# The first feed-forward's second products by features: split operands in three passes, and a turn back per group

### What does this kernel compute?

```python
x = x + tanh(g_xattn[0]) * window_attention(layernorm(x), ctx)
x = x + tanh(g_ffn[0])   * ffn0(layernorm(x))            # the change acts here
x = x + tanh(g_xattn[1]) * attention16(layernorm(x), ctx)
x = x + tanh(g_ffn[1])   * moe16(layernorm(x))

def ffn0(x):                                    # two routed experts (top 1) and a shared one
    masked = xf[None] * one_hot.T[:, :, None]
    h = relu(einsum('end,edh->enh', masked, w1) + b1[:, None, :])
    routed = (einsum('enh,ehd->end', h, w2) + b2[:, None, :]).sum(0)
    return routed + relu(xf @ sw1 + sb1) @ sw2 + sb2
```

### Which lines change?

The second products are made by features too: the second weights are the stationary operand and the hidden values move, in three passes of 128 x 512 with split operands. ScalarE, after rectifying, rounds each hidden buffer into a high part, and GpSimd subtracts to get the low part; both also split the second weights, in three pieces. A group's result then has features on the partitions, so ScalarE copies it out of PSUM and TensorE turns it back with four transposes, before VectorE's output step. GpSimd's constants for the expert gate move behind its 12th low part, its powers behind the 14th and the 17th. VectorE takes the maxima of attention step 2 ahead of the second group's output. The load of the second half of the expert weights waits for the last second product, since its place is used longer.

```diff
@@ -128,9 +128,9 @@
         w1s = [ups[:, k * 12:k * 12 + 12, :] for k in range(2)]
         we1s, we3s = ([ups[:, (2 * m + k) * (EC + 1):(2 * m + k + 1) * (EC + 1), :] for k in range(2)]
                       for m in range(2))
-        wvT = ups_raw[:, 24:32, :]
-
-        w2 = sb("w2", [P, 3 * FC, P])
+        wvT = v[:, GB - 1, :, :]
+        w2, w2l = both("w2", [P, 3 * FC, P])
+        w2s = [ups[:, 24:36, :], w2l]
 
         w1raw, we1raw, we3raw = ups_raw[:, 12:24, :], ups_raw[:, 9:18, :], ups_raw[:, 27:36, :]
         turned_raw, turned = both("turned", [P, 12 * N])
@@ -152,7 +152,8 @@
         gd = sb("gd", [P, GB])
         m0 = sb("m0", [P, GB])
 
-        tiles = sb("tiles", [P, 8 * N])
+        tiles, tiles_r = both("tiles", [P, 8 * N])
+        spare = sb("spare", [P, 2 * N], fp32r)
         free = [tiles[:, k * N:(k + 1) * N] for k in range(8)]
         xT, krT = free[0:2], free[2:4]
         sm, p0 = ([t.rearrange("p (b n) -> p b n", b=GB) for t in free[k:k + 2]] for k in (4, 6))
@@ -164,6 +165,8 @@
         fT = [[pair(3 * g + k) for k in range(3)] for g in range(NG)]
 
         hraw = free[0:4]
+        hl = [tiles_r[:, k * N:(k + 1) * N] for k in range(4)]
+        hh = [t[:, k * N:(k + 1) * N] for t, k in ((tiles_r, 6), (tiles_r, 7), (spare, 0), (spare, 1))]
         gtmp = ctxT[:, 0:N].rearrange("p (b n) -> p b n", b=GB)
 
         cn = sb("cn", [P, B, P])
@@ -243,7 +246,8 @@
         x3_hi = sem("x3_hi")
         fm_ready = sem("fm_ready")
         fT_full, fT_sb = sem("fT_full"), sem("fT_sb")
-        up_full, h_raw = sem("up_full"), sem("h_raw")
+        up_full, h_raw, h_hi, h_lo = sem("up_full"), sem("h_raw"), sem("h_hi"), sem("h_lo")
+        w2_hi, w2_lo, yt_sb, yt_full = sem("w2_hi"), sem("w2_lo"), sem("yt_sb"), sem("yt_full")
         dn_done = sem("dn_done")
         xb2_ready, x2_ready = sem("xb2_ready"), sem("x2_ready")
         cn_raw = sem("cn_raw")
@@ -333,6 +337,7 @@
             sp.dma_start(be2[:, :], be2_in).then_inc(ld["small"], 16)
             sp.wait_ge(up_full, 24)
             sp.dma_start(we1raw, we1_in).then_inc(ld["moe"], 16)
+            sp.wait_ge(dn_done, 24)
             sp.dma_start(we3raw, we3_in).then_inc(ld["moe"], 16)
             sp.wait_ge(misc_full, misc_uses("k_7"))
             sp.dma_start(we2, we2_in).then_inc(ld["we2"], 16)
@@ -392,21 +397,26 @@
                     power()
             power()
 
+            def second_low(n, k):
+                pool.wait_ge(w2_hi, n + 1)
+                low(w2s, w2, slice(4 * k, 4 * k + 4), (w2_lo, 1))
+
+            second_low(0, 2)
+
             put(pool.memset(maskb[:, :], 0.0), False, late_consts)
-            put(pool.memset(selr[:, :].bitcast(fp32), 0.0), True, late_consts)
-            for half in range(2):
-                put(pool.affine_select(out=selr[:, :].rearrange("k (c r m) -> k c r m", c=EC, r=2),
-                                       in_=selr[:, :].bitcast(fp32).rearrange("k (c r m) -> k c r m", c=EC, r=2),
-                                       compare_op=ALU.not_equal, fill=1.0, base=-32 * half,
-                                       pattern=[[-2, EC], [-1, 2], [0, 64]], channel_multiplier=1),
-                    True, late_consts)
-            put(pool.memset(gsp[:, :, :], PAD), False, late_consts)
-            put(pool.memset(msp[:, :, :], PAD), False, late_consts)
-            put(pool.memset(want[:, :, :], PAD), False, late_consts)
-            for g in range(NG):
-                put(pool.memset(cTs[g][:, :].bitcast(fp32), 0.0), False, late_consts)
-
-            assert done[late_consts] == NLATE
+            def gate_constants():
+                put(pool.memset(selr[:, :].bitcast(fp32), 0.0), True, late_consts)
+                for half in range(2):
+                    put(pool.affine_select(out=selr[:, :].rearrange("k (c r m) -> k c r m", c=EC, r=2),
+                                           in_=selr[:, :].bitcast(fp32).rearrange("k (c r m) -> k c r m", c=EC, r=2),
+                                           compare_op=ALU.not_equal, fill=1.0, base=-32 * half,
+                                           pattern=[[-2, EC], [-1, 2], [0, 64]], channel_multiplier=1),
+                        True, late_consts)
+                put(pool.memset(gsp[:, :, :], PAD), False, late_consts)
+                put(pool.memset(msp[:, :, :], PAD), False, late_consts)
+                put(pool.memset(want[:, :, :], PAD), False, late_consts)
+                for g in range(NG):
+                    put(pool.memset(cTs[g][:, :].bitcast(fp32), 0.0), False, late_consts)
 
             def mlp_bias(g):
                 pool.wait_ge(xh_ready, LN1 + g + 1)
@@ -426,11 +436,23 @@
                     pool.tensor_tensor(pr[s % 2][r], pr[s % 2][r], bc(rr[:, s % 2, 4 * r:4 * r + 4], P),
                                        op=ALU.mult).then_inc(pn_ready, 1)
 
-            mlp_bias(0)
-            mlp_bias(1)
-            power()
-            power()
-            attention_input(0)
+            def hidden_low(u):
+                pool.wait_ge(h_hi, u + 1)
+                pool.tensor_tensor(hl[u % 4], hraw[u % 4], hh[u % 4].bitcast(fp32), op=ALU.subtract).then_inc(h_lo, 1)
+
+            for u in range(24):
+                hidden_low(u)
+                if u in (4, 8):
+                    second_low(u // 4, u // 4 - 1)
+                if u in (6, 9):
+                    mlp_bias(u // 9)
+                if u == 11:
+                    gate_constants()
+                    assert done[late_consts] == NLATE
+                if u in (13, 16):
+                    power()
+                if u == 19:
+                    attention_input(0)
 
             def null_difference(s):
                 pool.wait_ge(nm_ready, s + 1)
@@ -639,17 +661,21 @@
 
             def mlp_down(u):
                 g, j = divmod(u, 12)
-                pe.wait_ge(h_raw, u + 1)
+                pe.wait_ge(h_lo, u + 1)
                 if u == 0:
-                    pe.wait_ge(ld["w2"], 16)
                     pe.wait_ge(*side_read("k5"))
                 if u == 12:
                     pe.wait_ge(*side_read("v7"))
-                for b in range(GB):
-                    mm = pe.matmul(bank[6 + g][:, b * P:(b + 1) * P], hraw[u % 4][:, b * P:(b + 1) * P],
-                                   w2[:, (j + 8) % 12, :], start=(j == b == 0), stop=(j == 11),
-                                   skip_group_check=True)
-                mm.then_inc(dn_done, 1)
+                if u in (0, 4, 8):
+                    pe.wait_ge(w2_lo, u // 4 + 1)
+                product(bank[6 + g][:, :], [w[:, (j + 8) % 12, :] for w in w2s], [hh[u % 4], hl[u % 4]],
+                        start=(j == 0), stop=(j == 11)).then_inc(dn_done, 1)
+
+            def mlp_turn(g):
+                pe.wait_ge(yt_sb, g + 1)
+                for b in range(GB):
+                    mm = pe.transpose(bank[1 + 5 * g][:, b * P:(b + 1) * P], raw[g][:, b * P:(b + 1) * P], ident[:, :])
+                mm.then_inc(yt_full, 1)
 
             def attention_rows(g):
                 if g == 0:
@@ -709,7 +735,7 @@
                 if s:
                     pe.wait_ge(oT_sb, s)
                 else:
-                    pe.wait_ge(x2_ready, 1)
+                    pe.wait_ge(x2_ready, 2)
                 for b in range(GB):
                     batch = slice(b * P, (b + 1) * P)
                     for r in range(2):
@@ -855,12 +881,16 @@
                     scores(1)
                 if u == 25:
                     second_unit("k", 1)
+                if u == 15:
+                    mlp_turn(0)
                 if u >= LAG:
                     mlp_down(u - LAG)
             query(2)
             for k in range(AHEAD, STEPS + 2):
                 if k < STEPS:
                     scores(k)
+                if k == 2:
+                    mlp_turn(1)
                 if k >= 3:
                     attend(k - 3)
                 for kind, n in UNITS.get(k, [])[:1]:
@@ -1044,6 +1074,16 @@
                     act.wait_ge(dn_done, u - 3)
                 act.activation(hraw[u % 4], bank[up_bank(u)][:, :], ACT.Relu,
                                bias=col(C_B1 + (u % 12 + 8) % 12)).then_inc(h_raw, 1)
+                act.wait_ge(h_raw, u + 1)
+                copy(hh[u % 4], hraw[u % 4]).then_inc(h_hi, 1)
+
+            def second_high(k):
+                act.wait_ge(ld["w2"], 16)
+                high(w2s, w2, slice(4 * k, 4 * k + 4), (w2_hi, 1))
+
+            def mlp_copy(g):
+                act.wait_ge(dn_done, 12 * (g + 1))
+                copy(raw[g], bank[6 + g][:, :]).then_inc(yt_sb, 1)
 
             def attention_rows(g):
                 if g == 0:
@@ -1118,11 +1158,16 @@
                     half, b = divmod(n, GB)
                     copy(v[:, b, 4 * half:4 * half + 4, :], b4(5)).then_inc(misc_read, 1)
 
+            second_high(2)
             for u in range(24):
                 if u == 3:
                     rows_out(0, 1)
                     rows_out(0, 2)
```

(13 more changed lines are left out.)

### What did one profiled run look like?

How to read it: one execution, slowest core, us unless ns; L and a number is a source line. 1 busy time by engine, 2 the same in 40 slices (tenths; PEclk the granted TensorE clock), 3 DMA queues, 4 the chain that set the end, 5 groups by cost and what they waited for, 6 DMA issues and landing times.

```text
span 255.2 us, 4933 instructions
## 1 busy us (share of the span) xinstructions
PE 229.6 (90%) x1718; PEld 185.9 (73%) x1718; DVE 172.1 (67%) x486; ACT 137.8 (54%) x439; POOL 76.3 (30%) x116
## 2 busy tenths in 40 slices
PE   0877999999999989899999998898899869999994
PEld 0454488888998856788878786677778658777884
DVE  2788998436432467775677747886797894786553
ACT  2476764564482667767677766786552212723220
POOL 5133584001300055355555535343450130000000
PEclk9999999999999999999999999999999989999999
DMA  6980000000000500000000000002000000000101
GB/s 214 364 323 1 3 0 1 3 0 0 3 0 3 185 1 4 1 3 0 3 0 4 0 4 0 0 3 94 3 0 1 3 0 0 0 4 0 41 0 44
DMA packets 3084, 8.36 MB, mean 33 GB/s; under 512 B 610, under 2 KB 1012, under 8 KB 3060
## 3 DMA queue, kind: packets, MB, share of 16 engines
q1 hardware_dynamic: 2772, 7.72, 8.3%
q10 hardware_dynamic: 288, 0.33, 0.4%
HBM read 7.52 MB, written 0.52 MB: 32 GB/s over the span
## 4 chain that ended last, share of the span: by engine, by line
PE 61%; DVE 22%; ACT 7%; issue 5%; POOL 2%; DMA 1%; DVEq 0%; POOLq 0%; ACTq 0%
PE bank L649 9%; PE bank L476 8%; PE bank L478 7%; PE bank L477 7%; PE bank L730 4%; PE bank L809 4%; PE bank L703 4%; PE bank L694 4%; PE bank L717 3%; DVE stats L1209 3%; ACT ctx L1090 2%; DVE kT L1556 1%; DVE kT L1550 1%; POOL rstd L363 1%; ACT tiles L928 1%
## 5 line engine op out<-in xcount | busy, mean ns | idle before, releaser
L928 ACT ACTIVATE tiles<-bank 128x512 f32<-128x512 f32 x34 | 20.8, 612 | 25.3 <-PE bank L478 20.9
L1441 DVE COPY turned_raw<-bank 128x512 f32<-128x512 f32 x32 | 22.0, 686 | 17.1 <-PE bank L703 16.9
L363 POOL TENSOR_TENSOR rstd<-ve,mhalf 128x4 f32<-128x4 f32 x12 | 12.2, 1017 | 54.7 <-DVE ve L1214 54.7
L1102 ACT ACTIVATE kT<-bank,cols 128x512 f32<-128x512 f32 x18 | 12.4, 687 | 29.9 <-PE bank L478 29.9
L476 PE MATMUL bank<-turned,ups 128*128 128x512 f32 x60 | 28.1, 468 | 0.0
L1045 ACT ACTIVATE tiles<-bank,cols 128x512 f32<-128x512 f32 x24 | 16.5, 687 | 20.5 <-PE bank L478 20.2
L649 PE MATMUL bank<-w,tiles 128*128 128x128 f32 x192 | 25.5, 277 | 0.0
L649 PEld LDWEIGHTS bank<-w,tiles 128*128 128x128 f32 x192 | 24.3, 191 | 1.7 <-issue 0.2
L478 PE MATMUL bank<-turned,ups 128*128 128x512 f32 x60 | 23.6, 394 | 0.0
L477 PE MATMUL bank<-turned,ups 128*128 128x512 f32 x60 | 23.5, 392 | 0.0
L1090 ACT ACTIVATE tiles<-bank,nm 128x128 f32<-128x128 f32 x64 | 22.4, 378 | 0.1
(11 more groups left out here) (229 smaller groups left out, 532.5 us busy)
## 6 DMA issues: line engine op xcount, KB each, us to landing
ups_raw<-in_we SPq DMA_DIRECT2D x2, 576.0 KB, 4.1
ups_raw<-in_w SPq DMA_DIRECT2D x1, 768.0 KB, 8.9
w<-in_w SPq DMA_DIRECT2D x1, 768.0 KB, 11.4
late_raw<-in_we SPq DMA_DIRECT2D x1, 576.0 KB, 3.6
xr<-in_x SPq DMA_DIRECT2D x2, 256.0 KB, 3.6
ctx<-in_ctx SPq DMA_DIRECT2D x1, 512.0 KB, 5.7
late_raw<-in_wkT SPq DMA_DIRECT2D x1, 512.0 KB, 6.5
ups_raw<-in_wvT SPq DMA_DIRECT2D x1, 512.0 KB, 9.4
```

Source lines behind the costliest of these rows:

```text
L928: return act.activation(dst, src, ACT.Copy, **kw)
L1441: dve.tensor_copy(pT[s % 2][r], bank[4][:, :]).then_inc(pT_sb, 1)
```

### What were the times without the change?

| what | us |
|---|---|
| time, median of 3 (255.48 to 256.9) | 255.6 |
| the profiled execution's own time | 256.99 |
| its span in the profile | 255.2 |
| PE busy | 229.6 (90%) |
| DVE busy | 172.1 (67%) |
| ACT busy | 137.8 (54%) |
| POOL busy | 76.3 (30%) |
| stretch 34.60 to 90.00 (55.40): PE / DVE / ACT / POOL busy | 55.31 / 28.67 / 28.72 / 9.85 |
| rectifying 128x512 on ACT (L1045), each | 0.69 |
| copying 128x512 on ACT (L928), each | 0.60 |
| four transposes of 128x128 on PE, in the chain that ended last | 0.44 |
| ACT starts rectifying unit 11 | 57.38 |
| unit 14's last pass on PE ends, and v7 follows | 64.19 |
| first group's output on DVE starts, its normalised rows end, PE turns them (L661) | 65.81, 71.27, 71.67 |

### What was predicted before the run?

TensorE binds before the change; GpSimd's list was to decide after it. Terms of 6.8 + 2 - 1.6 + 1 gave 8.2 us, taken as 7.4 us more, for a forecast of 263.0 us, range 258.0 to 266.5.

### Did it help?

New time over old: 1.0705, so slower.

The changed kernel takes 275.92 us, median of four runs (274.37 to 276.72), against 256.25 for the kernel before in the same comparison, 19.7 us more by these medians. The ratio is 1.0705 (95% interval 1.0639 to 1.0772); ratios here are estimated from the fast runs of both kernels and aren't the quotient of the medians. The forecast was 263.0, at most 266.5. The profiled execution took 276.2 us, with a span of 274.4.

A forecast was written before the change was run, and what follows sets the result against it.

The forecast's parts named there:

- three passes are cheaper for TensorE: Second products, 34.6 to 90 us: three passes cost about 0.71 us instead of 0.89, removing about 4.4 us over 24 units.
- The chain through GpSimd's list: From low part 11's end near 60.5, GpSimd's 5.05 + 1.31 + 1.31 + 1.02 and VectorE's 1.12 + 0.68 put v7 at about 71.
- the chain's start: Unit 11 is rectified from 57.38 us, so GpSimd's low part 11 ends near 60.5.
- the wait for the first group's normalised rows: First group's output, longer by a copy, a turn and a power behind low part 16: 2 us of wait added.
- the prediction's own sum of 8.2 us: Whole kernel: 6.8 for v7's lateness, 2 for the first group's wait, 1.6 given back, 1 in the attention loop.
- The discount: Taking 7.4 us instead of the sum of 8.2, since ScalarE and GpSimd catch up during the long wait.
- The attention loop's 1 us: Second group's output with its turn, put behind the maxima of attention step 2, costs about 1 us.
- the forecast's price: The two turns back on TensorE add 0.44 us each.

### Why was the prediction right in its direction and wrong in its size?

The change made the kernel 7.05% slower (275.9 us; 263.0 had been forecast), and the main cause is GpSimd. With GpSimd's 24 subtractions for the low parts left out, and TensorE's three passes, ScalarE's roundings and the turn back kept, the kernel was 1.1% slower instead of 7.05%; GpSimd's constants came earlier in it too, as GpSimd no longer waited for each unit. With 24 such subtractions put into the kernel before, and its biases, constants and powers moved to the places that they have in the changed kernel, that kernel was 4.3% slower. The harm goes three ways: GpSimd's list delays the powers, its subtractions slow VectorE, and TensorE's granted clock falls in the waits that follow. With every place in the list kept, but one cleared column in place of each subtraction, the kernel was 2.6% slower, so most of the loss hangs on the subtractions themselves and not on the order alone.

- **That three passes are cheaper for TensorE was right.** Units 10 and 11 start 2.08 us apart on TensorE in the changed kernel and 2.28 before; the forecast was 0.71 us a product instead of 0.89. TensorE was no longer what bound this stretch.
- **The chain through GpSimd's list was right, its length too.** The prediction put the constants, two low parts, the power, the context's scaling and v6's copy behind low part 11, 10.5 us in all. Measured: low part 11 ended at 63.55 and v7 began at 74.55, 11.0 us. With the constants and the power moved ahead, v7's wait fell from 7.8 to 1.92 us and the time to 269.7.
- **The first step that failed is the chain's start.** The prediction took unit 11's rectifying at 57.38 from the kernel before, and low part 11 to end near 60.5 (its own terms, 57.38 + 0.69 + 0.60 + 1.31, give 59.98). In the changed kernel the rectifying began at 60.48, as TensorE had by then waited 2.4 us for the turn of the second value weights, and some 2 us more in four shorter waits. With the low parts left out it still began at 59.01: the wait for the value weights fell to 0.8 us, and the four shorter ones stayed (2.2 us). So about half of the 3.1 us is GpSimd's. VectorE's list was late: four scalings beside GpSimd's subtractions took 3.78 us, 1.11 with the subtractions left out and 1.46 in the kernel before. The forecast priced a low part as time in GpSimd's list only, and not as a brake on VectorE. The other half belongs to the rest of the change. The traces point to ScalarE's roundings, which were priced inside the chain only: ScalarE's copy of a key tile, for which TensorE waited 0.68 us, began at 30.16 instead of 29.40, behind a rounding of 0.63. No run left the roundings out. By both, v7 came 10.5 us late instead of 6.8.
- **The second is the wait for the first group's normalised rows, taken as 2 us.** It was 3.7. The power stood behind low part 16, 2.3 us after VectorE had its variance (81.92 to 84.19), and the scaling took 3.01 us beside two subtractions instead of 2.07 in the kernel before, beside one addition.
- **The third is the granted clock, which no term held.** TensorE idled 7.8 and 3.7 us, and the clock was 0.50 (1.2 GHz) from 75 to 80 us and from 89 to 93, with TensorE full. Filling both waits with passes that nobody reads kept it at 1.00 and shortened the two stretches behind the waits by 4.9 us. Added to the prediction's own sum of 8.2 us, the three (3.7 for v7, 1.7 for the rows, 4.9 for the clock) make 18.5, against 19.2 between the two spans; this is a rough account, as the terms come from different runs.
- **The discount had no ground.** The prediction's sum was 8.2 us and it took 7.4, since ScalarE and GpSimd would catch up during the long wait. They did run out of work in it (ScalarE idled 9.4 us until 77.51, GpSimd 7.2 until 80.22), but no time came back: the next late normalisation held TensorE again, and the first query was 19.2 us late where v7 had been 10.5.
- **The attention loop's 1 us was about right.** It stood for the second group's output and its turn, placed behind the maxima of step 2. TensorE waited 1.29 us for VectorE's copy of turned values, behind the second group's output, and lost 1.3 us between the scores of steps 2 and 4.

The Trainium skill, page "SBUF — State Buffer", section "Who interferes with whom", says that VectorE and GpSimd share one pair of ports: a VectorE instruction in a two-port mode, which `tensor_scalar` can enter, and a GpSimd instruction exclude each other, and the one that issues second is held until the first has ended. The trace agrees: four scalings (`tensor_scalar`) take 1.11 us beside an idle GpSimd and 3.78 beside its subtractions. The Trainium skill, page "TensorE: Matmul & The Clock Gate", section "What's actually happening", gives 1.2 GHz as the clock behind idling; the 0.50 behind the wait of 7.8 us agrees.

Two things stay open. Without the low parts the kernel is still 1.1% slower, although the passes save some 4.5 us: TensorE's waits between 27 and 112 us sum to 7.3 us there against 2.5 before, and the two turns back cost 0.9 by the forecast's price. That leaves a loss of 1.2 us of the 2.7 that 1.1% are, so it doesn't explain all of it. And the clock also fell between 34 and 54 us in some runs and not in others (1.00 in the changed kernel's profile, 0.79 and 0.87 with constants and power moved), for which no cause was isolated.

### What carries over to other kernels?

Work given to an idle engine must be priced three times: as its own time, as the delay of all that stands behind it in that engine's list (here a power of 1.0 us that came 10 us later), and as what it does to an engine that it disturbs. Ask who waits at the end of each short item in that list, and put those items ahead of the bulk; moving the constants and one power ahead took the loss here from 7.05% to 5.3%. When a forecast makes TensorE idle for some microseconds, look for the granted clock behind such gaps and add the slower passes to the sum.

### What did the runs show that was not expected?

Moving 5 us of constants into a gap of 4 us in GpSimd's work, behind its fourth low part, brought nothing (ratio 1.0713 against 1.0705): VectorE's operations beside them, and beside the low part that now came right behind them, went from 0.69 to 1.53 us and from 0.17 to 1.29. A subtraction of 128 x 512 on GpSimd took 1.29 to 1.35 us on average with two different inputs and 1.1, at the least 1.04, with the same input twice.
